# Attention stages of a graph kernel: one-hots split around the scan and the tops, scores moved to the end of a group, one table word per tile for TensorE

**Trace summary.** One profiled execution on the slowest core, in us unless ns is written; L12 is line 12 of the kernel. 1 busy time (PEld: TensorE's weight loads), 2 busy tenths in 40 slices (PEclk: granted clock), 3 DMA queues, 4 the chain that ended last, 5 costly groups with the idle time before them and its releaser, 6 DMA issues. The chain is left out here.

```text
span 9303.5 us, 124679 instructions
## 1 busy us (share of the span) xinstructions
PE 4702.2 (51%) x20884; PEld 3548.9 (38%) x20885; DVE 4089.5 (44%) x13679; ACT 1835.7 (20%) x5176; POOL 6350.7 (68%) x6566
## 2 busy tenths in 40 slices
PE   0000055654755656885565553555555565355554
PEld 0000044443644445434444432444444444244453
DVE  7785055554311114326666654222222221555554
ACT  0000000000100001215555552000000000355553
POOL 2777777776677775767666656777767777277771
PEclk9999987776877777997777776777777777655555
DMA  1001045555333343344333332333343334333333
GB/s 50 2 2 38 2 151 156 156 156 132 118 105 104 105 102 77 117 159 114 107 107 109 107 83 72 105 104 105 105 93 105 105 105 100 105 80 79 79 79 69
DMA packets 446907, 894.64 MB, mean 96 GB/s; under 512 B 148278, under 2 KB 265268, under 8 KB 439732
## 3 DMA queue, kind: packets, MB, share of 16 engines
q0 software_dynamic: 276352, 607.67, 25.6%
q1 hardware_dynamic: 170164, 282.83, 9.1%
HBM read 767.69 MB, written 108.83 MB: 94 GB/s over the span
## 5 line engine op out<-in xcount | busy, mean ns | idle before, releaser
L563 POOL DMA_INDIRECT g_rows<-h,g_idx x1664 | 1594.1, 958 | 547.2 <-issue 505.6
L621 PE MATMUL g_part<-g_rows,g_hot 128*128 128x257 f32 (+1 forms) x3328 | 1216.8, 544 | 867.5 <-DMA g_rows<-h,g_idx 860.8
L621 PEld LDWEIGHTS g_part<-g_rows,g_hot 128*128 128x128 f32 x3328 | 927.9, 286 | 1124.4 <-issue 918.2
L1075 POOL DMA_INDIRECT k_x<-l_rows,l1a_idx x832 | 825.6, 992 | 389.2 <-issue 221.7
L1075 POOL DMA_INDIRECT k_x<-l_rows,l3a_idx x832 | 800.9, 963 | 405.3 <-issue 231.6
L216 POOL DMA_INDIRECT rec_dst<-so_rec_ring,so_addr_ring x781 | 773.7, 991 | 385.6 <-issue 240.0
L563 POOL DMA_INDIRECT l2r_rows<-support,l2r_idx x832 | 788.7, 948 | 279.6 <-issue 252.8
L563 POOL DMA_INDIRECT l2d_rows<-support,l2d_idx x832 | 789.3, 949 | 260.9 <-issue 253.1
L1212 PE MATMUL l1a_part<-k_x,l1a_hot 128*128 128x264 f32 x1664 | 657.0, 519 | 545.6 <-DVEq L1408 393.1
L621 PE MATMUL l2d_part<-l2d_rows,l2d_hot 128*128 128x256 f32 x1664 | 617.6, 551 | 446.7 <-DMA l2d_rows<-support,l2d_idx 441.0
L621 PE MATMUL l2r_part<-l2r_rows,l2r_hot 128*128 128x256 f32 x1664 | 610.1, 546 | 451.3 <-DMA l2r_rows<-support,l2r_idx 448.5
(11 more groups left out here) (424 smaller groups left out, 8458.5 us busy)
## 6 DMA issues: line engine op xcount, KB each, us to landing
g_keyrow<-edge_keys SPq DMA_DIRECT2D x104, 512.0 KB, 4.1
l_rows<-l1p_out SPq DMA_DIRECT2D x49, 1056.0 KB
g_rows<-h,g_idx POOLq DMA_INDIRECT x1664, 2.8
l1a_local_row<-edge_locals SPq DMA_DIRECT2D x52, 512.0 KB
l3a_local_row<-edge_locals SPq DMA_DIRECT2D x52, 512.0 KB
k_x<-l_rows,l1a_idx POOLq DMA_INDIRECT x832
l2d_rows<-support,l2d_idx POOLq DMA_INDIRECT x832, 2.7
l2r_rows<-support,l2r_idx POOLq DMA_INDIRECT x832, 2.7
```

Of the source, the lines that this page charges most:

```text
L563: pool.indirect_dma_start(out=rows[:, j, u, 0:width], out_offset=None, in_=table, in_offset=bass.IndirectOffsetOnAxis(ap=idx[:, j, u:u + 1 ...
L621: nc.tensor.matmul(flat(part[:, bass.ds(buckets[u] % RUNS, 1), 0:cols]), hot[:, j, u, :], rows[:, j, u, 0:cols], start=False, stop=True, s ...
L1075: pool.indirect_dma_start(out=rows[:, slot * GA + u, :], out_offset=None, in_=table, in_offset=bass.IndirectOffsetOnAxis(ap=idx[:, j, u:u ...
```

**Starting point.**

| | before |
|---|---|
| time, median of 3 runs | 9301.92 us (9300.86 to 9303.94) |
| time of the profiled execution | 9305.23 us |
| span of the profile | 9303.5 us |
| granted TensorE clock, mean | 0.758 |
| GpSimd busy | 6350.7 us (68%) |
| TensorE matmul busy | 4702.2 us (51%) |
| VectorE busy | 4089.5 us (44%) |
| ScalarE busy | 1835.7 us (20%) |

**Computes.**

```python
# second layer; the fourth is alike, with 2 heads, one relation and no floor of 0 under the maximum
scores = jnp.einsum('ehd,hd->eh', h_src, attn_src) + jnp.einsum('ehd,hd->eh', h_dst, attn_dst)
scores = jnp.where(scores > 0, scores, NEG_SLOPE * scores)
amax = jnp.maximum(jax.ops.segment_max(scores, dst, num_segments=n), 0.0)
w = jnp.exp(scores - amax[dst])
denom = jax.ops.segment_sum(w, dst, num_segments=n) + 1e-12
w = w / denom[dst]
msg = h_src * w[..., None]
out = jax.ops.segment_sum(msg, dst, num_segments=n)
```

**Modification.** On VectorE the one-hots of a group are made in two halves, one before `split_best` and one behind it, and `lower` and `make_hotT` go ahead of `make_scores`. On TensorE `turn_back` comes after tile 0 (before: tile 1), `deliver` after tile 2 (tile 5), `spread_top` after tile 6 (tile 10). On ScalarE the factors of a group are taken after 8 tiles (12), the repeats after 6 (10). The table word of a tile gets one more bit, the bank, in a VectorE pass of the sort, and TensorE and VectorE read this word alone where they read two.

```diff
--- before.py
+++ after.py
@@ -47,7 +47,8 @@
 ASIDE = {"e0": 26, "s0p": 90, "s1p": 90, "l1x": 8, "l1f": 10, "n1": 32, "l1p": 300, "l1d": 38, "n2": 30, "l2p": 44, "l3f": 6, "l3w": 4}
 BANKS = 2
 EMPTY = 64
-NEED = 256
+BANK = 256
+NEED = 512
 EPS = 1e-5
 SCAT_HALVES = ((0, 6), (6, 11))
 SG = 11
@@ -391,6 +392,11 @@
                         dve.drain()
                         nc.vector.tensor_tensor(rest[:, :], order.walk[:, :], rest[:, :], ALU.add)
                         dve.drain()
+                        nc.vector.tensor_scalar(order.walk[:, :], of, BANKS - 1, None, ALU.bitwise_and)
+                        dve.drain()
+                        nc.vector.scalar_tensor_tensor(out=rest[:, :], in0=order.walk[:, :], scalar=float(BANK), in1=rest[:, :],
+                                                       op0=ALU.mult, op1=ALU.add)
+                        dve.drain()
                         for at, need in ((0, ps_need), (T // 2, ps_need2)):
                             nc.vector.scalar_tensor_tensor(out=order.walk[:, at:at + T // 2], in0=need[:, :], scalar=float(NEED),
                                                            in1=rest[:, at:at + T // 2], op0=ALU.mult, op1=ALU.add)
@@ -1089,7 +1095,7 @@
                 act.wait_ge(ready, 1)
 
                 def copy_hot(k, h, from_h):
-                    act.wait_ge(hot_made, k + 1)
+                    act.wait_ge(hot_made, k * 2 + 2)
                     act.wait_ge(delivered, k + 1)
                     nc.scalar.copy(hotb[h][:, :, :], hot[from_h][:, :, :]).then_inc(hotb_made, 1)
 
@@ -1114,7 +1120,7 @@
                 def empty(k, u0, n):
                     what = walk_of(nc, mybir.EngineType.Activation, order, k * GA + u0, n)
                     for u in range(n):
-                        bank = flat(part[:, bass.ds(within((what[u] // EMPTY) % (NEED // EMPTY), BANKS), 1), 0:cols])
+                        bank = flat(part[:, bass.ds(within((what[u] // EMPTY) % (BANK // EMPTY), BANKS), 1), 0:cols])
                         row = flat(sums[:, bass.ds(within(what[u] % EMPTY, NB), 1), 0:cols])
                         act.wait_ge(summed, k * GA + (ring * GA + u0 + u + 1))
                         nc.scalar.copy(row, bank)
@@ -1138,15 +1144,15 @@
                     empty(k, 0, 4)
                     if comes(k + 2):
                         copy_hot(k + 2, j % 2, (j + 2) % 3)
-                    empty(k, 4, 6)
+                    empty(k, 4, 2)
                     if comes(k + 2):
                         repeat_follows(k + 2, j % 2)
                     if comes(k + 1):
                         fade(k + 1)
-                    empty(k, 10, 2)
+                    empty(k, 6, 2)
                     if comes(k + 1):
                         weigh(k + 1, (j + 1) % ring)
-                    empty(k, 12, 4)
+                    empty(k, 8, 8)
 
                 each_group(nc.scalar, step)
 
@@ -1201,15 +1207,15 @@
                                                 top_parts[:, u, :, :].rearrange("p a h -> p (a h)"), start=True, stop=True)
                     last.then_inc(top_spread, 1)
 
-                def sum_rows(g, j, tiles, buckets, needs, u0, also=None):
+                def sum_rows(g, j, tiles, walk, u0, also=None):
                     k, slot = g * CYCLE + j, j % ring
                     for u in tiles:
                         if u == 0:
                             pe.wait_ge(eased, k + 1)
                         if u % Q == 0:
                             pe.wait_ge(messages, k * NQ + (u // Q + 1))
-                        pe.wait_ge(emptied, (needs[u - u0] // NEED & 1023) + 1)
-                        nc.tensor.matmul(flat(part[:, bass.ds(buckets[u - u0] % BANKS, 1), 0:cols]), hot[j % 3][:, u, :],
+                        pe.wait_ge(emptied, (walk[u - u0] // NEED & 1023) + 1)
+                        nc.tensor.matmul(flat(part[:, bass.ds((walk[u - u0] // BANK) % BANKS, 1), 0:cols]), hot[j % 3][:, u, :],
                                          rows[:, slot * GA + u, :], start=False, stop=True,
                                          skip_group_check=True).then_inc(summed, 1)
                         if also:
@@ -1236,26 +1242,22 @@
                 def step(g, j):
                     k = g * CYCLE + j
 
-                    def half(u0):
-                        return (buckets_of(nc, mybir.EngineType.PE, order, k * GA + u0),
-                                walk_of(nc, mybir.EngineType.PE, order, k * GA + u0, G), u0)
-
-                    first = half(0)
                     near_one = spread_near(k + 2, j % 2, 0) if comes(k + 2) else None
-                    sum_rows(g, j, range(0, 2), *first, near_one)
+                    first = walk_of(nc, mybir.EngineType.PE, order, k * GA, G), 0
+                    sum_rows(g, j, range(0, 1), *first, near_one)
                     if comes(k + 1):
                         turn_back(k + 1)
-                    sum_rows(g, j, range(2, 4), *first, near_one)
-                    near_one = spread_near(k + 2, j % 2, G) if comes(k + 2) else None
-                    sum_rows(g, j, range(4, 6), *first, near_one)
+                    sum_rows(g, j, range(1, 3), *first, near_one)
                     if comes(k + 1):
                         deliver(k + 1, (j + 1) % 2)
-                    sum_rows(g, j, range(6, 8), *first, near_one)
-                    second = half(G)
-                    sum_rows(g, j, range(8, 11), *second)
+                    sum_rows(g, j, range(3, 4), *first, near_one)
+                    near_one = spread_near(k + 2, j % 2, G) if comes(k + 2) else None
+                    sum_rows(g, j, range(4, 7), *first, near_one)
                     if comes(k + 1):
                         spread_top(k + 1, (j + 1) % 2)
-                    sum_rows(g, j, range(11, GA), *second)
+                    sum_rows(g, j, range(7, 8), *first, near_one)
+                    second = walk_of(nc, mybir.EngineType.PE, order, k * GA + G, G), G
+                    sum_rows(g, j, range(8, GA), *second)
                     if comes(k + 2):
                         turn_scores(k + 2, j % 2)
 
@@ -1280,11 +1282,13 @@
                     nc.vector.tensor_scalar(idx[:, j, :], index[:, bass.ds(k * GA, GA)], shift, None,
                                             ALU.arith_shift_right).then_inc(staged, 1)
 
-                def make_hot(k, h):
-                    for u in range(GA if R == 1 else 0):
-                        last = nc.vector.tensor_scalar(hot[h][:, u, :], c.iota[:, :], order.local[:, bass.ds(k * GA + u, 1)], None,
-                                                       ALU.is_equal)
-                    for u0 in range(0, GA if R > 1 else 0, G):
+                def make_hot(k, h, half):
+                    u0 = half * G
+                    if R == 1:
+                        for u in range(u0, u0 + G):
+                            last = nc.vector.tensor_scalar(hot[h][:, u, :], c.iota[:, :], order.local[:, bass.ds(k * GA + u, 1)], None,
+                                                           ALU.is_equal)
+                    else:
                         last = nc.vector.tensor_tensor(
                             hot[h][:, u0:u0 + G, :], c.iota[:, :].rearrange("p (o n) -> p o n", o=1).broadcast_to([P, G, P]),
                             order.local[:, bass.ds(k * GA + u0, G)].rearrange("p (u o) -> p u o", o=1).broadcast_to([P, G, P]),
@@ -1398,12 +1402,11 @@
                     dve.drain().then_inc(lowered, 1)
 
                 def shrink_first(k):
-                    bucket, = buckets_of(nc, mybir.EngineType.DVE, order, k * GA, 1)
-                    need, = walk_of(nc, mybir.EngineType.DVE, order, k * GA, 1)
-                    hold(dve, emptied, (need // NEED & 1023) + 1, held)
+                    walk, = walk_of(nc, mybir.EngineType.DVE, order, k * GA, 1)
+                    hold(dve, emptied, (walk // NEED & 1023) + 1, held)
                     dve.wait_ge(shrunk, k + 1)
                     dve.wait_ge(summed, k * GA + ring * GA)
-                    a = flat(part[:, bass.ds(bucket % BANKS, 1), 0:cols]).rearrange("p (h c) -> p h c", h=H)
+                    a = flat(part[:, bass.ds((walk // BANK) % BANKS, 1), 0:cols]).rearrange("p (h c) -> p h c", h=H)
                     nc.vector.tensor_tensor(a, a, shrink[:, :].rearrange("p (h o) -> p h o", o=1).broadcast_to([P, H, C]), ALU.mult)
                     dve.drain().then_inc(eased, 1)
 
@@ -1420,7 +1423,8 @@
                     stage_indices(j, j)
                 for k in range(2):
                     make_hotT(0, k)
-                    make_hot(k, k)
+                    for half in range(2):
+                        make_hot(k, k, half)
                 make_scores(0, 0)
                 stage_indices(CYCLE, 0)
                 scan(0, 0)
@@ -1438,18 +1442,20 @@
                     if comes(k + 1):
                         scan(g, j + 1)
                     if comes(k + 2):
```

(12 more changed lines are left out.)

**After the run.** New time over old: 0.9913, so faster.

The kernel after takes 9220.77 us (median of 4 runs, 9215.80 to 9228.56) against 9302.93 us before (4 runs): ratio 0.9913, 95% interval 0.9900 to 0.9926. The profiled execution took 9228.56 us, the longest of the four, and its mean granted TensorE clock is 0.765.

A forecast was written before the change was run, and what follows sets the result against it. The prediction took no engine as full in the second layer's attention; the loop through VectorE's step set its 26 us group. Removed waits net 1.9 us a group, 97 us: 9302 to 9205, plus 10 put back, 9215 us, within 9175 to 9265.

The forecast's parts named there:

- net of VectorE's waits: Second layer's attention: two VectorE waits removed less a new one in `lower`, 1.9 us a group, 97 us over 51 groups.
- The wait before the tops goes: Second layer's attention: VectorE's wait for `deliver`, 169.4 us or 3.4 us a group, goes as `deliver` moves up three tiles.
- The wait for the exponentials goes: Second layer's attention: VectorE's wait for ScalarE's exponentials before weighing rows, 59.4 us or 1.2 us a group, goes.
- A new wait in `lower`: Second layer's attention: VectorE waits in `lower` for `spread_top`, put at about 1.1 us; 2.7 us a group given back.
- The cap: Second layer's attention: some 114 us of GpSimd's 149.8 us waits for TensorE could be won before GpSimd is full.
- The fourth layer gives nothing: Fourth layer's attention: GpSimd waits only 0.3 us at a time, its usual gap, so it is already full; no gain.
- The table word was left out of the sum: Sort: the added VectorE pass runs once and is left out of the sum.
- The way to a slower end: `spread_top` ahead of tile 7 holds GpSimd's gathers by half a microsecond more a group: 9328 us; chance of slower 0.05.
- The 10 us that the forecast put back: Whole kernel: 10 us added to 9205 us for the sort's pass and for stalls that the rows do not show.

**Why the prediction was right.**

The measured 9220.8 us lie 6 us above the forecast of 9215 us, and the gain came where it was forecast. The main cause is in the second layer's attention: a group of 16 tiles fell from 26.07 to 24.08 us, 101.5 us over 51 groups, because VectorE no longer stands still before the tops. Before, it waited there 169.4 us in all, and TensorE's sums waited 377.4 us for VectorE, once a group; after, these are 0.7 and 64.4 us, and TensorE waits 317.2 us for ScalarE, which goes through a group without a pause in 23.9 us. That the forecast's net of VectorE's waits, 97 us, met the 101.5 is in part luck: what bounded the gain is how long ScalarE and GpSimd need for a group, and the one wait that the forecast took off again did not set the pace. Point by point:

- **The wait before the tops goes (3.4 us a group).** Right: of 169.4 us 0.7 are left. But the forecast gave this to `deliver` coming three tiles earlier and to the half of the one-hots behind `split_best` alone. In the kernel before with the helpers moved up on TensorE and the one-hots in halves, and nothing else, the stage got 24.8 us longer, and the kernel went from 9308.5 to 9337.3 us: the scores stood next, and they need the near matmuls of tile 7, so 124.6 us came back as a wait for those. In the kernel after `lower` stands between the tops and the scores, and no wait for the near matmuls is left. That this order is what makes the moves pay is read from these waits: no run separates it from the earlier `spread_top` and ScalarE's new order, which came with it.
- **The wait for the exponentials goes (1.2 us).** Mostly: 59.4 us became 21.5, 0.4 us a group.
- **A new wait in `lower` (2.7 us).** Right in size: 121.4 us in 47 waits, 2.6 us each, though of its terms `spread_top` was put too long, at 1.1 us where TensorE needs 0.62 us for it (median, kernel before). It is slack: with `spread_top` two tiles earlier, in one run, it fell to 33.2 us, VectorE waited before the scores and for the exponentials instead, and the stage stayed at 1227.9 us.
- **The cap (114 us to be won before GpSimd is full).** Near: 101.5 us were won, GpSimd's waits for TensorE fell to 0.4 us each, its usual gap of 0.3 and little more, and the last groups already wait for its rows (27.4 and 26.6 us for two of the last three). But the engine that sets the groups in the middle of the stage is ScalarE. Its timeline in the second layer after the change (start us, us, engine, line, instructions, idle before and its releaser), and TensorE's sums of tiles 8 to 15 of the same group, show it:

```profile
4807.50 0.38 ACT L1126 COPY k_acc<-l1a_part  x1 [0.45 <-issue]
4807.95 0.38 ACT L1128 COPY l1a_part<-k_zeros 128x264 f32 x1
4811.79 0.38 ACT L1126 COPY k_acc<-l1a_part  x1 [3.45 <-issue]
...
4826.35 0.38 ACT L1126 COPY k_acc<-l1a_part  x1 [0.45 <-issue]
4826.80 0.38 ACT L1128 COPY l1a_part<-k_zeros 128x264 f32 x1
4827.63 0.38 ACT L1126 COPY k_acc<-l1a_part  x1 [0.45 <-issue]
4828.08 0.38 ACT L1128 COPY l1a_part<-k_zeros 128x264 f32 x1
```

```profile
4819.41 4.48 PE L1218 MATMUL l1a_part<-k_x,l1a_hot 128*128 128x264 f32 x16 [1.17 <-ACTq L1129]
```

  One tile costs 1.28 us, of which two copies are busy 0.76 us; the 0.45 us ahead of the first are there for tile after tile, whether the list of waits calls them "issue" or TensorE. TensorE's eight sums end by 4823.89 us, before ScalarE starts on the second of these tiles at 4826.35, so there the gaps are no wait for TensorE: they belong to ScalarE's own chain of copy, `drain`, copy, `drain`. Sixteen tiles, the cast (1.9 us), the repeats, the exponentials and the table words make the 23.9 us that nearly every group takes. In a run with only half of the one-hots cast, which leaves out a part of the computation, ScalarE's chain fell to 23.4 us a group, and so did the middle of the stage; but GpSimd, which gathered without a pause for 1250.6 us or 24.05 us a group, held the last groups up, and 9.2 us were won in the stage. With one of GpSimd's two scatters moved away as well it was another 17.5 us, at the end, and ScalarE's chain was still 23.4 us. So ScalarE holds the middle and GpSimd the end, and the two lie within some 0.2 us a group of one another.
- **The fourth layer gives nothing, being full of GpSimd.** The outcome was near, the reason wrong. It got 9.3 us longer, and half the cast taken off ScalarE alone made it 29.1 us shorter: ScalarE sets it after the change. Before the change the trace says the same, untested by a run: TensorE's sums wait there for ScalarE more than for anything else (8130 to 9150 us).

```profile
PE l3a_part L1212 <- ACTq L1123: 430.3, 134, 8.2
```

  GpSimd never waited there because the ring of slots lets it run ahead, some 60 us before the change (last gather issued at 9103.5 us, last tile at 9164.8). An engine without waits can be ahead as well as late; the end of the stage tells which. With ScalarE relieved GpSimd does become the next limit there: rows then come late by 30.8 us in the last groups. Of the loss, the middle 36 groups hold 9.0 us, 0.25 us a group: ScalarE now reads eight table words behind the exponentials where it read four, and its step there takes 0.93 us in place of 0.69. With ScalarE's old order put back in this layer the middle got 5.5 us shorter, but the stage still took 1060.9 us, since the first and last groups got longer; the moves on TensorE and VectorE alone, with ScalarE's order as before, had cost 8.0 us there. Which of these moves does it is not settled.
- **The table word was left out of the sum.** Alone it took 13.8 us off the kernel (ratio 0.9985), and the moves alone added 28.8, so the parts do not add up to the 82 us: the rest came only with all of it together.
- **The way to a slower end did not come.** `spread_top` ahead of tile 7 was to hold GpSimd's gathers; its waits for TensorE fell from 149.8 to 30.7 us.

The 10 us that the forecast put back, for the pass in the sort and for stalls, stand against the 9.3 us lost in the fourth layer and some 10 us elsewhere. The sum of stages: 101.5 us won in the second layer, 9.3 lost in the fourth; the rest, up to the 82 us of the medians, is some 10 us in stages that the change does not touch, and no run here tells how much of that is more than spread. TensorE's granted clock in the second layer's attention was 0.78 before and 0.82 after, but its matmuls were busy 787.7 and 778.5 us, 9.2 us apart, so the clock does not account for the 101.5 us.

The Trainium skill, Perfetto Trace Analysis, section Identifying the Most-Contended Engine, says that for VectorE, ScalarE and GpSimd the share of busy time finds the engine to work on. This trace agrees for GpSimd and not for ScalarE. The busy times of the second layer after the change (start:end us, length, then busy us and count of TensorE's matmuls, its weight loads, VectorE, ScalarE and GpSimd, clock, DMA share, GB/s):

```profile
4223.00:5452.00 1229.00, 778.47 (x5765) 530.58 (x5765) 890.33 (x1718) 761.61 (x1877) 918.49 (x896) 0.82 0.43 113
```

ScalarE is the least busy of these three, 761.6 of 1229 us or 62%, and yet it set the pace of the middle; GpSimd, the busiest with 918.5 us, held the end.

**What to carry to other kernels.**

A wait taken out of an in-order engine is won only if what stands next on that engine is ready; look at what the next instruction needs, and move the thing that is ready sooner in between. An engine whose gaps have the same length whoever is named as releaser may well be full, at any share of busy time: here ScalarE was, at 62%. Count its busy time and its fixed gaps for one group and set that against the group's length. When two engines are within half a microsecond a group of one another, relieving one of them shows the other, and the first groups, the middle and the last groups can have different limits.

**What the hardware showed that was not expected.**

Every sixth group is longer, in both layers and before the change too: 26.4 to 27.0 us among groups of 23.9 in the second layer after the change, 23.9 to 24.7 among 20.8 in the fourth. Six groups are one pass of the loop in the program, and at the turn ScalarE stands still for 3.45 us ahead of the copy at 4811.79 us in the timeline above, with nothing named as releaser but "issue" (at other turns the profile names TensorE). VectorE stands still as well, 3.18 us ahead of its scan at 4806.28 us. Six turns a layer at 2.2 to 3.1 us and 3.1 to 3.9 us more are some 16 us in the second layer and 21 in the fourth. From 4802 to 4812 us the DMA queues that the profile calls instruction carried 6 packets, from 4815 to 4825 us 2. The Trainium skill, Runtime: NRT & Kernel Launch, section Instruction fetch mechanics, says that a taken branch to an instruction outside the two pages that the engine holds makes it fetch that page before it goes on. The trace agrees in the place and in these packets; no run here changed the length of the loop, so the cause is not shown.

GpSimd's gap of 0.3 us between two gathers is there before and after the change, but its gathers are not of one length. Those of the second layer, before and after (count, busy us, mean ns, idle before):

```profile
L1075 POOL DMA_INDIRECT k_x<-l_rows,l1a_idx x832 | 825.6, 992 | 389.2 <-issue 221.7
L1081 POOL DMA_INDIRECT k_x<-l_rows,l1a_idx x832 | 849.3, 1021 | 275.8 <-issue 230.6
```

GpSimd was thus busy some 24 us longer in the stage with the same work, and its limit was nearer than the waits alone had said. Why a gather took longer is not shown.
